# The order of the turned pixels in a Fourier layer on one NeuronCore: turned by one instruction or by two, read in strides or in a row

## The chip, the core and the metric

The kernel runs on one core of a Trainium2 chip. The metric is the device time of one execution in microseconds (us), taken on that core. Three runs are shown; their median is what the prediction is about.

## The reference

The first and longest part is a tower of four Fourier layers over 64 images of 64 by 64 pixels. After a first linear map to 32 channels, each layer does

```
x_ft = rfft2(x)                                          # over both axes of the image
out  = einsum('bixy,ioxy->boxy', x_ft[:, :, :20, :20], w)  # 20 x 20 modes, 32 -> 32 channels
x1   = irfft2(out, padded with zeros to 64 x 33)
x2   = einsum('bchw,oc->bohw', x, cw) + cb
x    = gelu(x1 + x2)
```

and two small linear maps with a gelu between them bring the last layer's result to one value a pixel. Behind the tower stand an attention block and a mixture of 16 experts over the same tokens, both with a layer norm ahead. The change touches neither.

## The kernel before

Everything is float32. The kernel is written engine by engine, with semaphores between the engines; the order of the instructions in the program is the order on each engine. TensorE does all Fourier transforms as matmuls with constant tables.

Each layer (0 to 3) has two stages. First `mix` (L324) multiplies the 400 kept modes of all 64 images by the layer's weights and leaves the result in `mixed`. Then a loop goes over the 64 images (`image_loop`, L181; two images ahead of the loop, 60 in it, two behind it). For image v in layers 0 to 2, TensorE does in each pass:

- `inverse_h` (L391): 32 matmuls (64 instructions in the trace, as each float32 matmul stands in it twice) turn `u_sb` back along h and add into `x_ps`.
- `inverse_w` (L354) of the next image, from `tt` into `u_ps`. `tt` is loaded from `mixed` by two DMAs of SyncE (L210).
- `forward_w` (L415) of the image before the last, from `y_sb`.
- `convolve` (L380; in layer 0 L369, from the raw pixels) of the next image, from `x_in` into `x_ps`. `x_in` has two buffers; SyncE loads the next but one image into a buffer as soon as this step has read it (`load_x`, L213 to L222).
- `forward_h` (L405) of the image before, from `x_turned` into four banks of PSUM (`y_ps`).

ScalarE applies gelu to `x_ps` and writes `b_buf` (L514), stores `b_buf` to memory (L535, with `x_dram` called x_pixels in the trace), and copies the new spectrum (L519). VectorE (called DVE in the trace) does three turns an image, all with its transpose, which exchanges partitions and elements within blocks of 32 by 32: `turn_y` (L630, from `y_ps` to `y_sb`, two instructions), `turn_u` (L617, from `u_ps` to `u_sb`), and `turn_x` (L623, from `b_buf` to `x_turned`, one instruction over 1024 elements of every partition, both sides read and written in a row). `x_turned` has two buffers, `x_turned[0]` and `x_turned[1]`, halves of the tile x_turned_g.

Within one partition, `x_turned` holds the pixels in the order y, t, k, c, b (y is the half of 512 elements; t goes to 8, k to 2, c to 16, b to 2). `forward_h` wants, for each half of the bank, one value of k, and inside it the order c, t, b. So its matmul reads two adjacent elements, jumps 64 elements for the next t, and so on: a pattern that the trace writes as [2,8,16]. Its 16 matmuls of 256 columns use tiles of the array of 32 rows by 64 columns, eight of them side by side. `convolve` from layer 1 on uses tiles of 64 by 64, four side by side, with 512 columns read in a row.

In layer 3 there is no `forward_h` and no `turn_x`; two further matmul steps and their gelus stand in their place.

Of the kernel before, what the change touches and what calls it, by code (L numbers as in the profile page):

```python
# [81 lines left out]
def token_tower(nc, x_rows, x_cols, dft, mix_w, conv_w, conv_b, first_w, fc0_w, fc0_spec, fc1_w, fc1_b, fc2_w, fc2_b,  # L82
# [14 lines left out]
    with ExitStack() as ctx:  # L97
        def sb(name, shape, dt=f32):
            return ctx.enter_context(nc.sbuf_tensor(name, shape, dt))

        def sem(name):
            return ctx.enter_context(nc.semaphore(name))
# [4 lines left out]
        b_buf = [sb(f"b_buf{u}", [128, 1024]) for u in range(2)]  # L107
        x_turned_g = sb("x_turned_g", [128, 2048])
        x_turned = [x_turned_g[:, u * 1024:(u + 1) * 1024] for u in range(2)]
# [56 lines left out]
        act_b, dve_x, pe_y, dve_y = (sem(n) for n in ("act_b", "dve_x", "pe_y", "dve_y"))  # L166
# [6 lines left out]
        def after(eng, s, n):  # L173

            eng.wait_ge(s, n + 1)
# [96 lines left out]
        def _(pe):  # L272
# [123 lines left out]
            def forward_h(v, u):  # L396

                after(pe, dve_x, v + 1)
                after(pe, act_s, v)
                pe.sem_inc(passed, 1)  # L400
                for hh in range(2):
                    for q in range(4):
                        for y in range(2):
                            src = x_turned[u][q * 32:(q + 1) * 32, y * 512:(y + 1) * 512]
                            last = mm(y_ps[q][y * 64:(y + 1) * 64, :], fwd_h[hh][q * 32:(q + 1) * 32, :],  # L405
                                      src.rearrange("p (t k c b) -> p k c t b", t=8, k=2, b=2)[:, hh],
                                      start=hh == 0, stop=hh == 1, skip_group_check=True)
                last.then_inc(pe_y, 1)

# [28 lines left out]
            for layer in range(LAYERS):  # L438
# [5 lines left out]
                def layer_pass(i, half, u):  # L444
                    v = v0 + i
                    inverse_h(v)
                    if not at(i, GI - 1):
                        inverse_w(v + 1, parity, 1 - u, layer * (GI // 2) + half + 1 + u)
                    if not at(i, 0, 1):
                        forward_w(v - 2, parity)  # L450
                    if not at(i, GI - 1):
                        convolve(v + 1, layer, 1 - u, layer * (GI // 2) + half + 1 + u)
                    if not at(i, 0):
                        forward_h(v - 1, 1 - u)
# [15 lines left out]
                if layer < LAST:  # L470
                    image_loop(pe, layer_pass, UNROLL[layer])
                    forward_w(v0 + GI - 2, parity)
                    forward_h(v0 + GI - 1, 1)
                    forward_w(v0 + GI - 1, parity)
                else:
                    image_loop(pe, last_pass, UNROLL[layer])
                    fc1(GI - 1, 0, 1)
                    fc2(GI - 2, 0)
                    fc1(GI - 1, 1, 1)
                    fc2(GI - 1, 1)  # L480
                    after(pe, dve_h, GI)
# [84 lines left out]
        def _(dve):  # L566
# [53 lines left out]
            def turn_x(v, u):  # L620

                after(dve, act_b, v + 1)
                dve.transpose(x_turned[u][:, :], b_buf[u][:, :]).then_inc(dve_x, 1)  # L623

            def turn_y(v):

# [12 lines left out]
            for layer in range(LAYERS):  # L639
                v0 = layer * GI  # L640
                mix_evac(layer)
                turn_u(v0)

                def layer_pass(i, half, u):
                    v = v0 + i
                    if not at(i, 0, 1):
                        turn_y(v - 2)
                    if not at(i, GI - 1):
                        turn_u(v + 1)
                    turn_x(v, u)  # L650

                def last_pass(i, half, u):
                    v = v0 + i
                    if not at(i, GI - 1):
                        turn_u(v + 1)
                    if not at(i, 0, 1):
                        keep_h(i - 2)

                if layer < LAST:
                    image_loop(dve, layer_pass, UNROLL[layer])  # L660
                    turn_y(v0 + GI - 2)
                    turn_y(v0 + GI - 1)
                else:
                    image_loop(dve, last_pass, UNROLL[layer])
                    keep_h(GI - 2)
                    keep_h(GI - 1)
# [648 lines left out]
```

## Time and profile before

| what | value |
|---|---|
| median of three runs | 1966.76 us (1960.74 to 1967.13) |
| the profiled execution's own time | 1964.08 us |
| its span | 1962.3 us |
| TensorE busy in the span | 1708.9 us (87%) |
| VectorE busy | 1123.8 us (57%) |
| ScalarE busy | 698.7 us (36%) |
| DMA mean over the span | 137 GB/s |
| mean granted clock of TensorE | 0.912 of full |

The span is from the first to the last instruction of the profiled execution. The image loops of layers 0, 1 and 2, the only places with the changed instructions, lie roughly at 108 to 438, 492 to 801 and 849 to 1159 us from the span's start. In the rows below a stretch is given in the same way. PE is TensorE's matmuls, PEld its weight loads, and SPq and ACTq are DMA issues of SyncE and ScalarE.

### The profile page before, as it was taken

Reading aid. Unit: us, or ns where it says so; the run is one execution under the profiler, and the core shown is the slowest. Engines: PE = TensorE matmul, PEld = TensorE weight load, DVE = VectorE, ACT = ScalarE, POOL = GpSimd, SP = SyncE. Lnnn points to the kernel's source line nnn. Section 1 sums busy time; section 2 is a strip of 40 time slices with the busy share of each in tenths; the row PEclk is TensorE's granted clock in tenths of the full one; section 3 lists DMA queues with packets and bytes.
Section 4 is the critical chain, followed back from the end, with each engine's and each line's share of the span. In section 5 each row is a group of like instructions: output and inputs, shape, how many; then the busy total and the mean of one; then the engine's idle time right before and its main releaser. Section 6 shows DMA issues by size and latency. Waiting matters only on the chain. (4 is left out here: it accounts for less than half of the span.)

```text
span 1962.3 us, 99037 instructions
## 1 busy us (share of the span) xinstructions
PE 1708.9 (87%) x44176; PEld 993.9 (51%) x44176; DVE 1123.8 (57%) x1715; ACT 698.7 (36%) x903; POOL 91.2 (5%) x76
## 2 busy tenths in 40 slices
PE   6869999996799999859999989999999558686867
PEld 4746666665355555635555556334333244444343
DVE  4447777772578778437777763333333255464645
ACT  1312332331133333213333323555655325252534
POOL 0000000000000000000000000000000004040404
PEclk9979999997899999879999989999999859595959
DMA  5154434442577677366776752333333200000000
GB/s 173 60 211 140 137 131 141 137 147 103 214 244 251 242 248 246 108 244 233 245 245 242 252 177 72 119 120 126 120 118 120 86 1 1 11 0 11 0 5 5
DMA packets 106293, 269.16 MB, mean 137 GB/s; under 512 B 19198, under 2 KB 50623, under 8 KB 106080
## 3 DMA queue, kind: packets, MB, share of 16 engines
q1 hardware_dynamic: 71712, 140.36, 21.2%
q10 hardware_dynamic: 34496, 127.57, 18.6%
q8 instruction: 66, 1.08, 0.2%
q14 instruction: 19, 0.16, 0.0%
HBM read 138.91 MB, written 102.76 MB: 123 GB/s over the span
## 5 line engine op out<-in xcount | busy, mean ns | idle before, releaser
L514 ACT ACTIVATE b_buf<-ps 128x1024 f32<-128x1024 f32 x256 | 261.8, 1023 | 656.1 <-PE ps L391 652.6
L617 DVE STREAM_TRANSPOSE u_sb<-ps 128x1024 f32<-128x1024 f32 x256 | 320.1, 1250 | 271.5 <-PE ps L354 271.5
L391 PEld LDWEIGHTS ps<-consts,u_sb 64*64 64x64 f32 x16384 | 273.4, 136 | 139.5 <-issue 139.3
L630 DVE STREAM_TRANSPOSE y_sb<-ps 128x512 f32<-128x512 f32 x384 | 252.2, 695 | 157.9 <-PE ps L405 157.9
L391 PE MATMUL ps<-consts,u_sb 64*64 64x64 f32 x16384 | 299.3, 222 | 8.8 <-DVE u_sb L617 6.2
L405 PE MATMUL ps<-x_turned_g,consts 32*64 32x256 f32 x6144 | 258.9, 432 | 6.1 <-issue 6.1
L354 PE MATMUL ps<-tt,consts 64*64 64x256 f32 (+1 forms) x2048 | 219.6, 448 | 45.7 <-DMA tt<-mixed 45.5
L623 DVE STREAM_TRANSPOSE x_turned_g<-b_buf 128x1024 f32<-128x1024 f32 x192 | 231.1, 1204 | 2.5 <-ACT b_buf L514 2.5
L380 PE MATMUL ps<-x_in,conv_sb 64*64 64x512 f32 x1536 | 212.6, 619 | 11.6 <-DVE mixed L606 2.7
L405 PEld LDWEIGHTS ps<-x_turned_g,consts 32*64 32x64 f32 x6144 | 123.6, 135 | 144.5 <-issue 113.3
L415 PEld LDWEIGHTS ps<-consts,y_sb 128*32 128x32 f32 x7680 | 90.7, 113 | 127.4 <-DVE y_sb L630 120.3
L426 PE MATMUL ps<-b_buf,fc_sb 64*64 64x512 f32 x1024 | 140.1, 608 | 2.6 <-issue 2.6
L519 ACT ACTIVATE spec<-ps 128x200 f32 (+1 forms) x192 | 100.6, 524 | 87.6 <-PE ps L415 87.6
L415 PE MATMUL ps<-consts,y_sb 128*32 128x40 f32 x7680 | 114.8, 207 | 15.4 <-DVE y_sb L630 9.7
L637 DVE TENSOR_SCALAR y_sb<-ps,fc2b_sb 128x512 f32<-128x512 f32 x64 | 48.0, 750 | 104.5 <-PE ps L435 104.5
L369 PE MATMUL ps<-x_in,comb 64*64 64x64 f32 x4096 | 91.6, 226 | 14.9 <-PE ps L369 10.9
L1008 ACT ACTIVATE relu<-bank,b_sb 128x512 f32<-128x512 f32 x128 | 81.8, 685 | 63.9 <-PE bank L919 63.8
L338 PE MATMUL ps<-mixw,spec 128*32 128x128 f32 x3200 | 95.0, 283 | 3.6 <-issue 2.8
L541 ACT ACTIVATE spec<-ps,fc1b_sb 128x1024 f32<-128x1024 f32 x64 | 71.3, 1114 | 69.8 <-PE ps L426 69.8
L819 POOL TENSOR_TENSOR z_sb<-z_sb,weighed 128x512 f32<-128x512 f32 x64 | 82.0, 1281 | 294.8 <-DVE weighed L1191 294.2
L338 PEld LDWEIGHTS ps<-mixw,spec 128*32 128x32 f32 x3200 | 92.9, 115 | 5.3 <-issue 4.0
L541 ACT ACTIVATE x_turned_g<-ps,fc1b_sb 128x1024 f32<-128x1024 f32 x64 | 71.3, 1114 | 68.1 <-PE ps L426 68.1
(142 smaller groups left out, 1347.5 us busy)
## 6 DMA issues: line engine op xcount, KB each, us to landing
x_pixels<-b_buf ACTq DMA_DIRECT2D x192, 512.0 KB, 6.0
x_in<-x_pixels SPq DMA_DIRECT2D x192, 512.0 KB, 7.6
mixw<-in_mix_w ACTq DMA_DIRECT2D x40, 640.0 KB, 9.5
tt<-mixed SPq DMA_DIRECT2D x256, 60.0 KB
tt<-mixed SPq DMA_DIRECT2D x256, 40.0 KB
x_in<-in_x_cols SPq DMA_DIRECT2D x64, 64.0 KB, 3.6
x_a<-in_x_rows SPq DMA_DIRECT2D x16, 192.0 KB, 3.9
h_tokens<-y_sb SPq DMA_DIRECT2D x128, 8.0 KB
```

What stands on the lines that cost most here:

```text
L338: last = mm(ps[j * 32:(j + 1) * 32, bank, n * 128:(n + 1) * 128], spec[:, mode, j // 2, j % 2 * 32:(j % 2 + 1) * 32], mixw[:, mode, :], st ...
L354: last = mm(u_ps[cols, k, 0:n], inv_w[parity][rows, cols], tt[u][rows, 0:n], start=True, stop=True, skip_group_check=True)
L380: last = mm(x_ps[y * 64:(y + 1) * 64, x, :], conv_sb[x * 64:(x + 1) * 64, layer, :], x_in[u][x * 64:(x + 1) * 64, y * 512:(y + 1) * 512], ...
L391: last = mm(x_ps[x * 64:(x + 1) * 64, y, t * 64:(t + 1) * 64], u_sb[y * 64:(y + 1) * 64, t * 128 + x * 64:t * 128 + (x + 1) * 64], inv_h[y ...
L405: last = mm(y_ps[q][y * 64:(y + 1) * 64, :], fwd_h[hh][q * 32:(q + 1) * 32, :], src.rearrange("p (t k c b) -> p k c t b", t=8, k=2, b=2)[: ...
L415: last = mm(s_ps[j * 32:(j + 1) * 32, k * 40:(k + 1) * 40], y_sb[:, k * 128 + j * 32:k * 128 + (j + 1) * 32], fwd_w[parity], start=True, s ...
L426: last = mm(g_ps[y * F1F:(y + 1) * F1F, x, :], fc1_sb[x * 64:(x + 1) * 64, k, :], b_buf[u][x * 64:(x + 1) * 64, y * 512:(y + 1) * 512], st ...
L514: act.activation(b_buf[u][:, :], x_f, ACT.Gelu).then_inc(act_b, 1)
L541: act.activation(g_sb[u][:, 2 * k:2 * k + 2, :].rearrange("p a b -> p (a b)"), g_f, ACT.Gelu, bias=fc1b_sb[:, :]).then_inc(act_g, 1)
L617: dve.transpose(u_sb[:, :].rearrange("p (x o b) -> p o x b", o=C, b=2), u_ps.rearrange("p k (n o q) -> p o (k n) q", o=C, q=4)).then_inc(d ...
L623: dve.transpose(x_turned[u][:, :], b_buf[u][:, :]).then_inc(dve_x, 1)
L630: last = dve.transpose(y_sb[:, :].rearrange("p (k c q) -> p c k q", c=C, q=4)[:, n * 16:(n + 1) * 16], ps[:, 2 + 4 * n:4 + 4 * n, 0:256].r ...
```

## The change

The order inside `x_turned` becomes y, k, c, t, b, so that what `forward_h` reads for one k and one y is 256 elements in a row. The pattern that a transpose of all 1024 elements would need has one dimension too many, so `turn_x` is written as two instructions, one for each y. They read `b_buf` in a row as before and write pairs of elements: 16 elements apart within a block.

```
@@ forward_h
-                            src = x_turned[u][q * 32:(q + 1) * 32, y * 512:(y + 1) * 512]
+                            src = x_turned[u][q * 32:(q + 1) * 32, y * 512 + hh * 256:y * 512 + (hh + 1) * 256]
                             last = mm(y_ps[q][y * 64:(y + 1) * 64, :], fwd_h[hh][q * 32:(q + 1) * 32, :],
-                                      src.rearrange("p (t k c b) -> p k c t b", t=8, k=2, b=2)[:, hh],
+                                      src,
                                       start=hh == 0, stop=hh == 1, skip_group_check=True)
@@ turn_x
                 after(dve, act_b, v + 1)
-                dve.transpose(x_turned[u][:, :], b_buf[u][:, :]).then_inc(dve_x, 1)
+                for y in range(2):
+                    half = slice(y * 512, (y + 1) * 512)
+                    last = dve.transpose(x_turned[u][:, half].rearrange("p (k c t b) -> p t k c b", k=2, c=16, t=8),
+                                         b_buf[u][:, half].rearrange("p (t k c b) -> p t k c b", t=8, k=2, c=16))
+                last.then_inc(dve_x, 1)
```

On VectorE, two passes of the loop of layer 0 stand in this order before (L630 writes y_sb, L617 u_sb, L623 x_turned):

```order
 L630 STREAM_TRANSPOSE y_sb<-ps 128x16x8x4 x2
 L175 REGISTER_ALU x2
 L617 STREAM_TRANSPOSE u_sb<-ps 128x32x16x2
 L623 STREAM_TRANSPOSE x_turned_g<-b_buf 128x1024
 L175 REGISTER_ALU
 L630 STREAM_TRANSPOSE y_sb<-ps 128x16x8x4 x2
 L175 REGISTER_ALU
 L617 STREAM_TRANSPOSE u_sb<-ps 128x32x16x2
 L623 STREAM_TRANSPOSE x_turned_g<-b_buf 128x1024
```

and in this one after the change (the lines have moved: L625 is `turn_x`, L634 `turn_y`):

```order
 L634 STREAM_TRANSPOSE y_sb<-ps 128x16x8x4 x2
 L175 REGISTER_ALU x2
 L617 STREAM_TRANSPOSE u_sb<-ps 128x32x16x2
 L625 STREAM_TRANSPOSE x_turned_g<-b_buf 128x8x32x2 x2
 L175 REGISTER_ALU
 L634 STREAM_TRANSPOSE y_sb<-ps 128x16x8x4 x2
 L175 REGISTER_ALU
 L617 STREAM_TRANSPOSE u_sb<-ps 128x32x16x2
 L625 STREAM_TRANSPOSE x_turned_g<-b_buf 128x8x32x2 x2
```

Each pass has one transpose more at the same place, and nothing else has moved. On the other four engines the instructions and their order are those of before; only the read pattern of L405 differs.

## Rows read from the trace of the kernel before

**Rows 1.** The page's groups: line, engine, operation, names, count, busy, mean, idle before.

```profile
L617 DVE STREAM_TRANSPOSE u_sb<-ps 128x1024 f32<-128x1024 f32 x256 | 320.1, 1250 | 271.5 <-PE ps L354 271.5
...
L405 PE MATMUL ps<-x_turned_g,consts 32*64 32x256 f32 x6144 | 258.9, 432 | 6.1 <-issue 6.1
...
L623 DVE STREAM_TRANSPOSE x_turned_g<-b_buf 128x1024 f32<-128x1024 f32 x192 | 231.1, 1204 | 2.5 <-ACT b_buf L514 2.5
```

**Rows 2.** Timeline, a pass of layer 0: start, length (us), engine, line, count, idle.

```profile
334.78 1.20 DVE L623 STREAM_TRANSPOSE x_turned_g<-b_buf 128x1024 f32<-128x1024 f32 x1
...
335.48 1.27 PE L405 MATMUL ps<-x_turned_g,consts 32*64 32x256 f32 x32
...
336.68 1.16 PE L391 MATMUL ps<-consts,u_sb 64*64 64x64 f32 x64
336.81 1.32 DVE L630 STREAM_TRANSPOSE y_sb<-ps 128x512 f32<-128x512 f32 x2 [0.83 <-PE ps L405]
...
337.66 0.82 PE L354 MATMUL ps<-tt,consts 64*64 64x384 f32 x8
...
338.41 0.58 PE L415 MATMUL ps<-consts,y_sb 128*32 128x40 f32 x40
```

**Rows 3.** Timeline, a pass of layer 1.

```profile
667.29 1.09 PE L380 MATMUL ps<-x_in,conv_sb 64*64 64x512 f32 x8
...
668.31 1.31 PE L405 MATMUL ps<-x_turned_g,consts 32*64 32x256 f32 x32
668.43 0.33 SPq L219 DMA_DIRECT2D x_in<-x_pixels  x1
...
669.55 1.16 PE L391 MATMUL ps<-consts,u_sb 64*64 64x64 f32 x64
669.66 1.31 DVE L630 STREAM_TRANSPOSE y_sb<-ps 128x512 f32<-128x512 f32 x2 [0.47 <-PE ps L405]
...
672.07 1.09 PE L380 MATMUL ps<-x_in,conv_sb 64*64 64x512 f32 x8
```

**Rows 4.** Timeline, the same two steps late in two stages.

```profile
877.90 1.99 PE L380 MATMUL ps<-x_in,conv_sb 64*64 64x512 f32 x8
...
1167.74 2.01 PE L405 MATMUL ps<-x_turned_g,consts 32*64 32x256 f32 x32 [0.77 <-issue]
```

**Rows 5.** Windows: stretch, length, busy time of the five engines, granted clock, DMA.

```profile
877.90:879.90 2.00, 2.00 (x21) 0.39 (x21) 0.00 (x0) 0.52 (x1) 0.00 (x0) 0.50 0.44 174
1167.70:1169.80 2.10, 2.01 (x32) 0.96 (x32) 0.00 (x0) 0.00 (x0) 0.00 (x0) 0.50 0.00 0
669.50:674.20 4.70, 4.55 (x159) 2.49 (x152) 3.69 (x4) 1.55 (x2) 0.00 (x0) 1.00 0.67 239
335.40:340.50 5.10, 4.89 (x219) 3.40 (x210) 3.84 (x5) 1.56 (x2) 0.00 (x0) 1.00 0.41 138
```

**Rows 6.** Windows of L405 alone, 62 images each: PE busy, PEld busy, clock, DMA.

```profile
110.00:438.00 328.00, 81.34 (x1978) 39.10 (x1984) 0.98 0.41 141
508.00:801.00 293.00, 82.73 (x1984) 39.36 (x1984) 0.99 0.69 241
866.00:1159.00 293.00, 82.63 (x1984) 39.52 (x1984) 0.99 0.69 240
```

**Rows 7.** DVE's groups by form, 500 to 780 us.

```profile
L630 DVE STREAM_TRANSPOSE y_sb<-ps 128x512 f32<-128x512 f32 x114 | 74.9, 695 | 34.2 <-PE ps L405 34.2
```

**Rows 8.** Tile x_in, loads' times to landing: 660 to 720, 950 to 1050, 1300 to 1500.

```profile
DMA to landing us min/median/max: 7.8/8.1/8.5
...
DMA to landing us min/median/max: 7.8/8.2/8.4
...
DMA to landing us min/median/max: 3.4/3.6/4.1
```

**Rows 9.** Waits, 950 to 1150 us: who waited for whom, us, times, longest.

```profile
PE ps L380 <- DMA x_in<-x_pixels: 0.9, 5, 0.2
```

**Rows 10.** Timeline, behind the last image of layer 0.

```profile
440.73 1.25 DVE L623 STREAM_TRANSPOSE x_turned_g<-b_buf 128x1024 f32<-128x1024 f32 x1 [0.86 <-ACT b_buf L514]
```

## The prediction, made before the changed kernel was run

> **What bounds the kernel now.** I read the page's groups first, to see what the changed instructions cost in all; then the timeline of one pass of layer 0 and one of layer 1, to see who waits for whom; then windows by stage; and last the loads of x_in. All three changed pieces occur once an image in layers 0 to 2, so 192 times: the step L405 is busy 258.9 us, the turn L623 231.1 us [rows 1]. Nothing else can change directly.
>
> In layer 0 the bound is TensorE alone. A window of one pass, 5.10 us, has 4.89 us of matmul [rows 5], and each step starts a little before the one ahead has ended: L405 at 335.48 lasts 1.27, L391 starts at 336.68, L354 at 337.66, L415 at 338.41 [rows 2]. VectorE works 3.84 us of such a window and stands idle for 0.83 us ahead of L630, because L630 turns what L405 wrote [rows 2, 5]. DMA is at 138 GB/s, little against what comes later.
>
> In layers 1 and 2 a pass takes less, because L380 replaces the slower L369, but the pixels now come back from memory. From the L380 at 667.29 to that at 672.07 it is 4.78 us [rows 3]. TensorE has 4.55 us of matmul in a window of 4.70, so it looks like the bound again [rows 5]. But the loads of x_in tell another thing. The load issued at 668.43 fills the buffer that the L380 at 667.29 to 668.38 has just read, and it is wanted two images later. Two passes of 4.78 less the 1.14 from the start of L380 to the issue leave 8.4 us. The loads there take 8.1 in the median and 8.5 at most, and in layer 2 8.2 and 8.4; in layer 3, where nothing is stored, 3.6 [rows 3, 8]. So many loads land with almost nothing to spare, and the trace does show L380 waiting for x_in [rows 9], though only 0.9 us in five times; most such waits would hide in the gap that the weight loads have ahead of L380 anyway. I read layers 1 and 2 as bound by TensorE and by the transfers at once, within some 0.1 us an image.
>
> **The read of L405.** A matmul group in tiles costs what its busiest tile streams. L380 has four tiles and two instructions of 512 columns for each (8 in the trace), L405 has eight tiles and four instructions of 256 (32 in the trace): both put 1024 columns through each tile. L380 takes 1.09 us [rows 3]. L405 takes 1.27 and 1.31 in the two passes [rows 2, 3], and over 62 images of each layer 81.34 / 62 = 1.31, 82.73 / 62 = 1.33 and 82.63 / 62 = 1.33 us [rows 6]. The one reads in a row, the other in pairs 64 elements apart. The tile shape differs too, so I looked for a place where both run at the other level of the clock. At a granted clock of 0.50, that is at 1.2 GHz, L380 takes 1.99 us and L405 2.01 [rows 4, 5]. There the small tiles cost 0.02 us and nothing else. At 2.4 GHz the excess is 1.32 - 1.09 = 0.23. What appears only at the fast clock looks like a reader that can't fetch pairs quickly enough, not like the cost of more tiles or more weight loads. I take L405 in a row as 1.09 + 0.02 = 1.11 us, hence 0.21 us less an image where the clock is full. The bounds: nothing (the small tiles cost 0.2 at the fast clock for another reason), and 0.24 (the full 1.33 - 1.09).
>
> A rule of the Trainium skill speaks against this. "Advanced Engine Details and Errata", section SBUF Cachelines, has SBUF lines of 16 bytes and wants at least two hits on a line for full speed. The pair of 4-byte elements gives two hits, so by it the old pattern should already run at full speed, and the edit would save 0. Rows 3 and 4 speak for a loss all the same; the rule is one of the rivals below.
>
> **The turn in two instructions.** The trace has no 128x512 transpose from SBUF to SBUF. From below: half of L623's 1.204 us, so two cost 1.20 and nothing is lost. From above: two of L630, at 695 ns [rows 7], are 1.39; in the timeline the pair takes 1.31 to 1.32, since the second starts before the first has ended [rows 2, 3]. The pairs that are now written: L617 writes pairs too, 64 elements apart, and takes 1250 ns for 1024 elements, 46 ns over L623, which writes in a row [rows 1]; and it reads PSUM, which may be the reason for the 46. So strided pairs seem free on VectorE's write side. I take 1.31, which is 0.11 more an image, 0.11 x 192 = 21 us of work. It lies in the idle time ahead of L630: 0.83 us in layer 0 and 0.47 in layer 1 [rows 2, 3]. That cover gets shorter as L405 ends 0.21 earlier, and 0.47 - 0.21 - 0.11 = 0.15 remains. If it were gone, L630 would start late, and L415 waits for it: L630 ends at 338.13 and L415 starts at 338.41 in rows 2, so another 0.1 or 0.2 could be taken before TensorE is held. What reads the turned pixels is the L405 of the next pass, over 3 us later, so the later signal holds nobody. Only behind the last image of each layer, where gelu, L623, L405, L630 and L415 follow one another with nothing beside them [rows 10], the 0.11 counts: 3 x 0.11 = 0.3 us. There L405 runs at 0.50 of the clock [rows 5] and gets nothing back.
>
> **Where the 0.21 us ends.** In layer 0 every step up to the next L405 hangs on TensorE's own order or on ScalarE's gelu, which starts when L391 ends, so all of them move with it. The first and last images run at a slow clock, which leaves about 61 passes: 61 x 0.21 = 12.8 us.
>
> In layers 1 and 2 the loop of a load is: L380 reads the buffer, the issue follows, 8.1 to 8.5 us pass, L380 starts two images on. L405 is not in it. While loads bind, a shorter L405 only makes TensorE wait ahead of L380 or L354. Two passes can't be shorter than 1.14 + 8.1 + about 0.1 for the signal = 9.34, or 4.67 an image, if the landing time stays; over the windows of rows 6 a pass is 293 / 62 = 4.73. That is 0.06 an image, and where transfers saturate at 240 GB/s it is less. I take 0.025 x 124 = 3 us for both layers. The bounds: nothing, and 0.21 x 124 = 26 us if a quicker issue is served as quickly.
>
> Sum: 12.8 + 3 - 0.3 = 15.5 us. Against the profiled execution's own 1964.1 (span 1962.3 and 1.8 around it) that is 1948.6; against the median of the runs, 2.7 higher, 1951.3. I predict 1950.
>
> **Rivals.**
>
> A, the read was not the cost. By the rule of pairs, or because eight small tiles collide at the fast clock whatever they read, L405 stays at 1.32. Then 21 us of VectorE work are added under cover and 0.3 us outside it: 1967. Against it stands the equality at half clock; for it, that no matmul of this shape reads in a row in this trace. Chance 0.15.
>
> B, the transfers give way. The landing time of 8 us may be a queue that builds because TensorE lets it, with loads and stores finding each other in a worse order than they need. Then layers 1 and 2 gain 0.15 to 0.21 an image: 19 to 26 us more, 1966.8 - 13 - 22 = 1932. Against it: landing is already more than double that of layer 3 [rows 8]. Chance 0.12.
>
> C, slower: the strided write. If a transpose from SBUF is not held back by its source, a pair every 16 elements could halve its rate; two instructions then take 2.4 us, 1.2 more. In layers 1 and 2 VectorE becomes the bound: 1.31 + 1.25 + 2.4 = 4.96, less 0.1 for overlapping starts, is 4.86 against 4.73, so +0.13 to +0.25 an image with a wait for L354, 16 to 31 us over 124. In layer 0 a pass was 5.1 and becomes 4.89, just over VectorE's 4.86 but with its waits about 5.1: no gain. Total 1966.8 + 23 = 1990. It decides once the two turns cost over 0.47 - 0.21 = 0.26 us more, plus the 0.1 to 0.2 ahead of L415. L617 speaks against it. Chance 0.07.
>
> D, half the read's excess stays (collisions between tiles), L405 at 1.21: 6 us in layer 0 and 1 to 2 in the others, 1959. Chance 0.12.
>
> **Chances and range.** The forecast has 0.54. A change of under 0.3%, or 5.9 us, can't be told from none here. Faster: forecast, B and most of D, 0.76. Same: A and a little of D, 0.17. Slower: 0.07. The forecast's own range is 1945 to 1955. The range reaches toward A and D above and most of the way to B below: 1936 to 1964.
>
> **What would show it.** L405's group near 1.11 us an image and its wait-free length equal to L380's; the two turns together at 1.2 to 1.4 us; the pass of layer 0 shorter by 0.2, with VectorE's idle time ahead of L630 down from 0.83 to about 0.5; in layers 1 and 2 a pass of 4.65 to 4.73, idle TensorE ahead of L380 or L354, put down to x_in or tt, and loads that still take 8 us. I am wrong if L405 stays at 1.3, if layers 1 and 2 shorten like layer 0, or if L630 waits for nothing.

## The result, and the profile after

The changed kernel takes 1943.84 us in the median of four runs (1941.36 to 1949.66), the one before 1966.95 over its four. The ratio is 0.9888, 95% interval 0.9851 to 0.9925: about 22 us less. Against the bound of 0.3% it is clearly faster. The prediction said 1950, within 1936 to 1964; a gain of 16 to 17 us was foretold and one of 22 to 23 came. So the time lies inside the stated range, but 1 us outside the forecast's own range of 1945 to 1955.

The profiled execution took 1942.57 us, its span 1940.8. First the groups of the page, as in [rows 1]: line, engine, operation, names, count, then busy time and mean of one, then idle time ahead.

```profile
L625 DVE STREAM_TRANSPOSE x_turned_g<-b_buf 128x512 f32<-128x512 f32 x384 | 242.6, 670 | 2.5 <-ACT b_buf L514 2.5
L405 PE MATMUL ps<-x_turned_g,consts 32*64 32x256 f32 x6144 | 223.3, 395 | 6.5 <-issue 6.5
```

L405 is busy 223.3 us where it was 258.9, and a lone instruction takes 395 ns instead of 432. The turn L625 (once L623) is busy 242.6 us instead of 231.1. Here is a pass of layer 0, the counterpart of [rows 2]; columns are start, length, engine, line, names and count, and in brackets the idle time of the engine ahead of it:

```profile
329.33 1.26 DVE L625 STREAM_TRANSPOSE x_turned_g<-b_buf 128x512 f32<-128x512 f32 x2
...
330.03 1.12 PE L405 MATMUL ps<-x_turned_g,consts 32*64 32x256 f32 x32
...
331.08 1.16 PE L391 MATMUL ps<-consts,u_sb 64*64 64x64 f32 x64
331.26 1.32 DVE L634 STREAM_TRANSPOSE y_sb<-ps 128x512 f32<-128x512 f32 x2 [0.66 <-PE ps L405]
...
332.06 0.82 PE L354 MATMUL ps<-tt,consts 64*64 64x384 f32 x8
...
334.92 1.12 PE L405 MATMUL ps<-x_turned_g,consts 32*64 32x256 f32 x32
```

From one L405 to the next it is 4.89 us. Nothing else in the pass has changed: L391 still starts just before L405 ends, 1.05 us after its start, where it was 1.20. VectorE still waits, 0.66 us, ahead of its L634. In layer 0 this wait changes from image to image: its median over the layer went from 0.97 to 0.75 us.

A pass of layer 1, the counterpart of [rows 3]:

```profile
665.58 0.24 PEld L354 LDWEIGHTS ps<-tt,consts 64*64 64x64 f32 x8
...
666.54 1.06 SPq L210 DMA_DIRECT2D tt<-mixed  x2
...
666.93 1.09 PE L380 MATMUL ps<-x_in,conv_sb 64*64 64x512 f32 x8
...
667.95 1.12 PE L405 MATMUL ps<-x_turned_g,consts 32*64 32x256 f32 x32
...
669.00 1.16 PE L391 MATMUL ps<-consts,u_sb 64*64 64x64 f32 x64
669.27 1.31 DVE L634 STREAM_TRANSPOSE y_sb<-ps 128x512 f32<-128x512 f32 x2 [0.28 <-PE ps L405]
670.16 0.24 PEld L354 LDWEIGHTS ps<-tt,consts 64*64 64x64 f32 x8
670.19 0.86 PE L354 MATMUL ps<-tt,consts 64*64 64x384 f32 x8
...
671.51 1.09 PE L380 MATMUL ps<-x_in,conv_sb 64*64 64x512 f32 x8
...
674.74 0.24 PEld L354 LDWEIGHTS ps<-tt,consts 64*64 64x64 f32 x8
```

This pass takes 4.58 us. The gap to look at is between L391 and L354. Their matmuls start 0.98 us apart in layer 0, before [rows 2] and after (331.08 to 332.06 above); here it is 1.19 (669.00 to 670.19). TensorE waits there for `tt`. The view of waits hardly names it (0.2 us once between 520 and 780 us), since the last matmuls of L391 still run while the weight loads of L354 are held. It is seen in the landings, that is, in the semaphore's increments by which a load tells that its data has arrived: in 54 of 61 images of layer 1 and 55 of layer 2, L354 starts 0.135 us after the last landing of its `tt`, the shortest distance in either layer; before, in 7 and 15.

The loads of `tt` form a loop like that of `x_in`, and its terms can be read off. `tt` has two buffers. L354 starts at 665.58 and its buffer is issued anew at 666.54, 0.96 us later. From this issue to the last landing it takes 8.10 us, the median in both layers (8.05 to 8.12). The weight loads of L354 follow 0.10 us later, at 674.74. The sum is 9.16 us for two passes, or 4.58 for one, which is the pass that is measured.

By stage, from the starts of the first and last L391 of each layer in the two traces: layer 0 took 330.4 us and takes 319.1, layer 1 309.5 and 304.2, layer 2 309.8 and 303.3. That is 11.3 + 5.3 + 6.6 = 23.2 us; all stages that the change does not touch are 1.7 us longer together, and 23.2 - 1.7 is the 21.5 us by which the spans differ. The mean pass, without the first dozen and the last of each layer, went from 5.08 to 4.89, from 4.66 to 4.58 and from 4.69 to 4.58.

### The profile page after: what moved, and what is told of

It is laid out like the page before. It is cut to its first block and busy times, and to the rows that moved or that the text cites. A ratio compares the mean times of both kernels' runs of the same rounds, so it can differ in the third digit from the quotient of the medians.

```text
span 1940.8 us, 99229 instructions
## 1 busy us (share of the span) xinstructions
PE 1688.2 (87%) x44176; PEld 996.7 (51%) x44176; DVE 1135.2 (58%) x1907; ACT 698.4 (36%) x903; POOL 90.9 (5%) x76
## 5 line engine op out<-in xcount | busy, mean ns | idle before, releaser
L617 DVE STREAM_TRANSPOSE u_sb<-ps 128x1024 f32<-128x1024 f32 x256 | 320.1, 1251 | 291.8 <-PE ps L354 291.8
L391 PEld LDWEIGHTS ps<-consts,u_sb 64*64 64x64 f32 x16384 | 272.1, 136 | 123.0 <-issue 123.0
L634 DVE STREAM_TRANSPOSE y_sb<-ps 128x512 f32<-128x512 f32 x384 | 252.4, 695 | 101.2 <-PE ps L405 98.6
L391 PE MATMUL ps<-consts,u_sb 64*64 64x64 f32 x16384 | 298.1, 222 | 9.9 <-DVE u_sb L617 6.6
L354 PE MATMUL ps<-tt,consts 64*64 64x256 f32 (+1 forms) x2048 | 222.2, 453 | 50.8 <-DMA tt<-mixed 47.0
L625 DVE STREAM_TRANSPOSE x_turned_g<-b_buf 128x512 f32<-128x512 f32 x384 | 242.6, 670 | 2.5 <-ACT b_buf L514 2.5
L405 PE MATMUL ps<-x_turned_g,consts 32*64 32x256 f32 x6144 | 223.3, 395 | 6.5 <-issue 6.5
L380 PE MATMUL ps<-x_in,conv_sb 64*64 64x512 f32 x1536 | 211.1, 617 | 4.1 <-DVE mixed L606 2.7
L405 PEld LDWEIGHTS ps<-x_turned_g,consts 32*64 32x64 f32 x6144 | 116.6, 134 | 132.7 <-issue 113.9
```

The source lines that it names most:

```text
L354: last = mm(u_ps[cols, k, 0:n], inv_w[parity][rows, cols], tt[u][rows, 0:n], start=True, stop=True, skip_group_check=True)
L380: last = mm(x_ps[y * 64:(y + 1) * 64, x, :], conv_sb[x * 64:(x + 1) * 64, layer, :], x_in[u][x * 64:(x + 1) * 64, y * 512:(y + 1) * 512], ...
L391: last = mm(x_ps[x * 64:(x + 1) * 64, y, t * 64:(t + 1) * 64], u_sb[y * 64:(y + 1) * 64, t * 128 + x * 64:t * 128 + (x + 1) * 64], inv_h[y ...
L617: dve.transpose(u_sb[:, :].rearrange("p (x o b) -> p o x b", o=C, b=2), u_ps.rearrange("p k (n o q) -> p o (k n) q", o=C, q=4)).then_inc(d ...
L625: last = dve.transpose(x_turned[u][:, half].rearrange("p (k c t b) -> p t k c b", k=2, c=16, t=8), b_buf[u][:, half].rearrange("p (t k c b ...
L634: last = dve.transpose(y_sb[:, :].rearrange("p (k c q) -> p c k q", c=C, q=4)[:, n * 16:(n + 1) * 16], ps[:, 2 + 4 * n:4 + 4 * n, 0:256].r ...
```

## The experiments

### One half of the change at a time

In the first run L405 reads in a row, and `turn_x` is the single instruction of before:

```
                 after(dve, act_b, v + 1)
-                for y in range(2): ...                     # the two instructions
+                dve.transpose(x_turned[u][:, :], b_buf[u][:, :]).then_inc(dve_x, 1)
```

> L405 reads 256 elements in a row as after the change, but the turn is the one instruction of before, so the pixels reach the matmuls in a wrong order. Theory (the whole gain comes from the read): L405 takes 1.12 us an image as after the change (1.31 to 1.33 before), the pass of layer 0 is 4.89 us, passes of layers 1 and 2 are 4.58, and the total is that of after, 1944, within 3 us. Rival (the new order of the writes helps too, or costs under cover): the total differs from 1944 by over 5 us, and VectorE's 1.20 against 1.26 us for the turn shows in the pass of a layer.

Measured: 1946.17 us in the median, ratio 0.9893 (0.9863 to 0.9922), the ratio of the whole change. The group of L405 over 520 to 780 us in it, columns as above:

```profile
L405 PE MATMUL ps<-x_turned_g,consts 32*64 32x256 f32 x1824 | 63.8, 387 | 0.0
```

63.8 us for 57 images, 1.12 each. The passes were 4.89, 4.58 and 4.58 us. As far as the runs can tell, the whole gain is in the read.

In the second run the turn is the new one and L405 reads as before:

```
-                            src = x_turned[u][q * 32:(q + 1) * 32, y * 512 + hh * 256:y * 512 + (hh + 1) * 256]
+                            src = x_turned[u][q * 32:(q + 1) * 32, y * 512:(y + 1) * 512]
-                                      src,
+                                      src.rearrange("p (t k c b) -> p k c t b", t=8, k=2, b=2)[:, hh],
```

> The turn is the new one in two instructions, but L405 reads in pairs 64 elements apart as before, so the pixels reach the matmuls in a wrong order. Theory (the turn costs 0.06 us an image, all of it in VectorE's idle time): L405 stays at 1.31 to 1.33 us, the passes are those of before (5.10, 4.67, 4.69), and the total is that of before, within 3 us. Rival (the strided writes disturb TensorE's reads or hold VectorE): L405 above 1.36 us or the total over 1970.

Measured: 1962.45 us, ratio 0.9986 (0.9972 to 1.0000), so the turn costs nothing that can be measured. Its groups, 520 to 780 us:

```profile
L405 PE MATMUL ps<-x_turned_g,consts 32*64 32x256 f32 x1760 | 73.0, 428 | 0.0
L625 DVE STREAM_TRANSPOSE x_turned_g<-b_buf 128x512 f32<-128x512 f32 x110 | 69.9, 674 | 0.0
```

L405 stays at 73.0 / 55 = 1.33 us. VectorE pays 2 x 0.67 less the overlap, 1.27 us for the pair against 1.20 (1.26 in the changed kernel), and the wait ahead of L634 swallows it.

### Is it the pairs or the small tiles?

The prediction inferred from two steps at half clock that the tiles are innocent. This run tests it at the full clock: L380, which has four big tiles, reads its pixels in pairs.

```
-  x_in[u][x * 64:(x + 1) * 64, y * 512:(y + 1) * 512], start=True, ...
+  x_in[u][x * 64:(x + 1) * 64, y * 512:(y + 1) * 512].rearrange("p (t c b) -> p c t b", t=8, b=2), start=True, ...
```

> The kernel after the change, but L380 (layers 1 to 3, four tiles of 64x64, 512 columns) reads x_in in pairs 64 elements apart instead of in a row, so its result is wrong. Theory (the pairs alone are slow at the full clock, whatever the tiles): L380's 1.09 us become 1.30 to 1.35 in layers 1 to 3, and a lone instruction's 589 ns become 640 to 700. Rival (the pairs are slow only with eight small tiles, as twice as many readers collide): L380 stays within 0.03 of 1.09 us.

Measured, timeline of layer 1:

```profile
644.32 1.30 PE L380 MATMUL ps<-x_in,conv_sb 64*64 64x512 f32 x8
645.55 1.12 PE L405 MATMUL ps<-x_turned_g,consts 32*64 32x256 f32 x32
```

L380 goes from 1.09 to 1.30 us, L405 beside it reads in a row and stays at 1.12. The pairs do it, with big tiles as with small ones.

The other side of the argument is the half clock, where the prediction compared L405 in pairs with L380 in a row. Now each can be compared with itself. These are L405 in a row, behind layer 2 of the changed kernel, and L380 in pairs, early in layer 2 of this run:

```profile
1147.06 2.02 PE L405 MATMUL ps<-x_turned_g,consts 32*64 32x256 f32 x32 [0.76 <-issue]
```

```profile
865.17 1.99 PE L380 MATMUL ps<-x_in,conv_sb 64*64 64x512 f32 x8
```

The granted clock is 0.50 at both. In [rows 4] L405 took 2.01 in pairs and L380 1.99 in a row. At half clock the pattern makes no difference to either.

The whole kernel took 1961.63 us, in a single run. Its passes of layers 1 and 2 are 4.63 us in the median, only 0.05 above the changed kernel's, although L380 takes 0.21 more. So TensorE had time to spare in the changed kernel's 4.58.

### Which patterns are slow?

Two runs on the kernel before, with another pattern of 256 columns in each layer:

```
-  src.rearrange("p (t k c b) -> p k c t b", t=8, k=2, b=2)[:, hh],
+  (src.rearrange("p (t k c b) -> p k c t b", t=8, k=2, b=4)[:, hh],     # layer 0
+   src.rearrange("p (t k c b) -> p k c t b", t=8, k=2, b=1)[:, hh],     # layer 1
+   src.rearrange("p (n k b) -> p k n b", k=2, b=2)[:, hh])[layer],      # layer 2
```

> The kernel before with three other read patterns in L405, 256 columns each, so wrong pixels: in layer 0 runs of four elements with jumps of 64, in layer 1 single elements with jumps of 32 (one element from each 128 bytes), in layer 2 pairs with jumps of 4 (each pair in the next 16 bytes). Pairs with jumps of 64 took 1.31 to 1.33 us in all three layers before, a row takes 1.12. Theory A (what costs is the number of elements taken at each place, whatever the distance): fours near 1.12 us, singles well above 1.33 (1.6 to 2.2), near pairs 1.3 as the far pairs. Theory B (what costs is the distance jumped): near pairs 1.12, fours still over 1.2. Theory C (any pattern that isn't a row costs the same): 1.3 in all three.

The expectation misstates one pattern: the single elements of layer 1 lie 64 elements apart, as the pairs and the fours do, not 32. Timeline, one L405 of layers 0, 1 and 2:

```profile
302.04 1.12 PE L405 MATMUL ps<-x_turned_g,consts 32*64 32x256 f32 x32
...
704.03 2.35 PE L405 MATMUL ps<-x_turned_g,consts 32*64 32x256 f32 x32
...
1003.30 1.16 PE L405 MATMUL ps<-x_turned_g,consts 32*64 32x256 f32 x32
```

With jumps of 64 elements, runs of four cost what a row costs, pairs 0.19 to 0.20 more, and single elements over twice as much (median 2.39 us). But pairs with jumps of 4 take 1.16. So theory A fails on the near pairs and B on the fours; C fails on both. Run length and distance both matter. The whole kernel took 2021.43 us with these patterns. The second run, 1943.76 us in all, looks at the distance:

```
+  src.rearrange("p (m k c b) -> p k c m b", m=(64, 32, 16)[layer], k=2, b=2)[:, hh],
```

> The kernel before with L405 reading pairs at other distances, so wrong pixels: jumps of 8 elements in layer 0, 16 in layer 1, 32 in layer 2. Measured so far: a row 1.12 us, jumps of 4 1.16, jumps of 64 1.31 to 1.35. Theory (the cost of a pair grows with how many places of a bank the pattern comes back to): a rise with distance, 1.16 to 1.2 at 8, 1.2 to 1.3 at 16 and 1.3 at 32. Rival (only adjacent 16-byte lines are nearly free, anything farther costs the same): 1.31 to 1.35 at all three. Second rival (64 is special): 1.16 at all three.

```profile
302.75 1.17 PE L405 MATMUL ps<-x_turned_g,consts 32*64 32x256 f32 x32
...
639.77 1.12 PE L405 MATMUL ps<-x_turned_g,consts 32*64 32x256 f32 x32
...
1042.52 1.16 PE L405 MATMUL ps<-x_turned_g,consts 32*64 32x256 f32 x32
```

The medians over a layer are 1.18 us at jumps of 8, 1.12 at 16 and 1.15 at 32, against 1.31 to 1.32 at 64. Each of these patterns ran in one layer only; the old pattern differed by 0.01 between the three. There is no rise with distance; my theory falls, and the second rival (64 is special) is closest, with 0.03 to 0.06 us at 8 and 32 that it doesn't explain. Two facts say that more than the pattern of one reader counts: in layer 0 of the kernel before, L405 took 1.35 us for even images and 1.27 for odd ones, so the buffer or what runs beside it seems to matter, and in the changed kernel both take 1.12. What in the memory makes 64 bad for pairs stays open.

### What bounds layers 1 and 2 now?

The changed kernel was run again, to compare with the two runs after it:

> The changed kernel itself, on the same chip as the two that follow, to compare with. 1944 us, within 5; passes of layers 1 and 2 at 4.58 us, with TensorE waiting for tt ahead of L354.

Measured: 1942.24 us, ratio 0.9880 (0.9857 to 0.9903), and passes of 4.58 us again. In both traces of it nearly every pass from the fifteenth image to the last but one takes 4.54 to 4.62 us.

The landings suggest how a transfer can bind while the DMA engines together move 250 GB/s in the mean and are busy 0.72 of the time. Of the 16 increments that a load of `x_in` gives in the changed kernel, 12 come 3.6 to 4.2 us after the issue (medians of their places in the order), the next two at 4.3 and 4.9 and the last two at 7.7 and 7.8. A few of the DMA engines are late, two of them above all. And a load of `tt` gives 3 landings, not 16. The Trainium skill, "DMA: Bandwidth & Descriptors", section "Why a DMA increments its semaphore by 16 and not by 1", says that such a DMA uses as many engines as the largest number up to 16 that divides the slowest dimension of both sides, and that the sequencer writes the increments of the others at once. The source of a `tt` load has two partitions in its slowest dimension and the destination 40: two engines. One early write and two engines make the 3 landings that the trace has. So the remedy to try is to split by source partition, 20 rows each:

```
-  sp.dma_start(tt[i % 2][rows:rows + 2 * MODES, 0:n],
-               mixed[i:i + GI + 1:GI, :, part, :].rearrange("r k a c -> r k (a c)")).then_inc(ld_tt[i % 2], 16)
+  for r in range(2):
+      sp.dma_start(tt[i % 2][rows + r * MODES:rows + (r + 1) * MODES, 0:n],
+                   mixed[i + r * GI:i + r * GI + 1, :, part, :].rearrange("r k a c -> r k (a c)")).then_inc(ld_tt[i % 2], 16)
...
-  pe.wait_ge(ld_tt[u], loads * 32)
+  pe.wait_ge(ld_tt[u], loads * 64)
```

> The changed kernel, with each of the two loads of tt per image split into two, one for each source partition, so four DMAs of 20 rows from one partition each instead of two of 40 rows from two partitions. Same bytes. The landings show that 12 of the 16 increments of a 512 KB load of x_in come after 3.3 to 4 us and the last four after 4.5 to 8 us, and that a load of tt gives only 3 landings where x_in gives 16. Theory (each tt load uses few of the 16 engines, and these set the pass in layers 1 and 2): x_in lands in 4 to 5.5 us, TensorE no longer waits for tt or x_in, and the passes of layers 1 and 2 fall from 4.58 to 4.38 to 4.42 us, which TensorE or VectorE then bounds: 22 us less, 1920 to 1926. Rival (the transfers are bound by bytes a second, 250 GB/s): the pass stays at 4.55 to 4.6 and the total at 1944. Second rival (VectorE binds at once): 4.45 to 4.5, 1930 to 1936.

Measured: 1933.78 us, ratio 0.9834 (0.9812 to 0.9855). The trace has 10.9 landings for a load of `tt`; 11 follow from ten engines by that rule. `x_in` lands in 4.4 and 4.1 us (medians of layers 1 and 2), and the median pass is 4.42. But the mean pass stays at 4.66 and 4.70: one pass in six or so is late by 0.7 us or more (most by under 1.6, one by 2.8), and some by less. What TensorE waits for is `x_in`, as the waits between 950 and 1120 us say (us in total, times, longest):

```profile
PE ps L381 <- DMA x_in<-x_pixels: 9.1, 10, 1.8
```

The queue of SyncE shows the cause (start, length, queue, line, DMA, count):

```profile
640.18 0.42 SPq L220 DMA_DIRECT2D x_in<-x_pixels  x1
640.64 4.20 SPq L211 DMA_DIRECT2D tt<-mixed  x4
644.94 0.41 SPq L220 DMA_DIRECT2D x_in<-x_pixels  x1
645.73 4.07 SPq L211 DMA_DIRECT2D tt<-mixed  x4
```

The four issues hold the queue for over 4 us of a pass of 4.42. In the changed kernel two took 1.06 us. So the next load of `x_in` is not issued 1.14 us after the start of `convolve`, as in the changed kernel, but 3.8 to 3.9 us after it in the median, and up to 5.2. It lands sooner than before, but it leaves late. The mechanism was right, and over half of its gain was lost to a queue that I had counted as free: 8.5 us came of the 22 expected. The kernel before with the same split:

> The kernel before with the same split of the loads of tt. Theory: TensorE alone bounds layers 1 and 2 then, at 4.61 us a pass as in the undisturbed passes of before, against 4.67 and 4.69 in the mean: 124 x 0.07 = 9 us less than before, 1956 to 1960, so that the change of the read, made on top of it, is worth 35 us in all (1958 to 1923) and no longer 23. Rival (bytes a second): no gain, 1967.

Measured: 1953.10 us, ratio 0.9946 (0.9925 to 0.9966), with the same full queue, so it says little more than that `tt` held the kernel before too.

Then only the 384-column load was split, and the other left whole:

```
+  parts = [slice(i, i + 1), slice(i + GI, i + GI + 1)] if part is EVEN else [slice(i, i + GI + 1, GI)]
+  step = 2 * MODES // len(parts)
+  for r, src in enumerate(parts):
+      sp.dma_start(tt[i % 2][rows + r * step:rows + (r + 1) * step, 0:n],
+                   mixed[src, :, part, :].rearrange("r k a c -> r k (a c)")).then_inc(ld_tt[i % 2], 16)
...
+  pe.wait_ge(ld_tt[u], loads * 48)
```

> The changed kernel with only the 384-column load of tt split by source partition; the 256-column load stays one DMA of 40 rows. With both loads split, an undisturbed pass of layers 1 and 2 took 4.42 us, but each of the four issues then held SyncE's queue for 0.97 us in the mean against 0.51 for an unsplit one (4 x 0.97 + 0.42 = 4.3 us of a pass of 4.42), and one pass in six or so came 1 to 1.5 us late, waiting for x_in. Theory (those late passes come from SyncE's queue being full): three issues take 2 x 1 + 0.5 + 0.4 = 2.9 us, the late passes go, nearly all passes of layers 1 and 2 take 4.42 to 4.45 us, and the total is 1922 to 1928. Rival (the transfers themselves stall, whoever issues them): the late passes stay and the total is 1930 to 1938. Second rival (one unsplit load is enough to hold the busiest engines): all passes at 4.5 to 4.58, 1938 to 1944.

Measured: 1914.53 us in the median of six (1910.00 to 1920.46), ratio 0.9741 (0.9716 to 0.9766), below the range that I gave and the fastest version of the study. All passes of layers 1 and 2 behind the first dozen but the last take 4.42 us to within 0.01. `x_in` lands in 5.0 us in the median where the changed kernel has 7.8, and is issued 2.1 us after the start of `convolve` in the median and 3.1 at most: SyncE's issues hold the queue for 2.9 us of a pass, not for 4.2. Two of the last rows of its waits between 950 and 1100 us (who waited for whom, us in total, times, longest):

```profile
PEld ps L394 <- issue: 13.1, 34, 0.4
...
DVE y_sb L637 <- PE ps L408: 9.5, 34, 0.4
```

No DMA stands in any row of that view: TensorE bounds the stage, and VectorE still waits 9.5 / 34 = 0.28 us an image ahead of `turn_y`. The windows of L391's operand u_sb show the pace, 520 to 760 us, first in the changed kernel and then in this one (length, PE busy, PEld busy, DVE busy, clock, DMA share, GB/s):

```profile
520.00:760.00 240.00, 60.42 (x3328) 53.27 (x3328) 66.28 (x53) 1.00 0.72 249
```

```profile
520.00:760.00 240.00, 62.74 (x3460) 55.34 (x3460) 67.53 (x54) 1.00 0.80 260
```

54 images in 240 us instead of 52, at 260 GB/s instead of 249. Bytes a second were not the limit. Last, the same split on the kernel before:

> The kernel before with the 384-column load of tt split by source partition, as in the 1915 us version, but the turn and the read of before. Theory (with the transfers out of the way TensorE alone bounds all three layers, so the read is worth its full 0.20 us in each): passes of layers 1 and 2 at 4.61 to 4.64 us, total 1955 to 1960, so the change of the read made on top of it is worth 40 to 45 us. Rival (before was bound by the transfers about as much as the changed kernel was): passes of 4.5 us or less, total under 1945.

Measured: 1946.72 us in the median of six, ratio 0.9902 (0.9881 to 0.9924). The passes are as expected, 4.62 and 4.62, so TensorE alone bounds them. The total is 8 us below the range that I gave. A part of this is that the first dozen images of a layer, where transfers pile up most, gain too: layers 1 and 2 take 303.0 and 303.7 us in the profiled execution, 6.4 and 6.1 less than before, where the steady passes alone would give 2 to 4. That execution was the slowest of the six (1953.72 us), so where the rest comes from isn't shown. On top of this version the change of the read is worth 0.9741 / 0.9902, 1.6% or 32 us. Over the three loops of the two traces it is 38 us (332.7, 303.0 and 303.7 to 318.8, 293.5 and 289.1), which may be too much, as one of the two traces is of so slow an execution. Without the split, the change of the read is worth 22.

## Why the prediction was right, and where it missed

**The read.** L405 was put at 1.11 us and is 1.12. The saving in the steady passes is 0.19 us and not 0.21, as L405 took 1.31 there: the 1.33 of [rows 6] includes the images at the slow clock. The argument, that two steps with as many columns a tile cost the same at half clock and not at full clock, held, and the run with pairs in L380 shows it: 1.09 to 1.30 at the full clock, 1.99 in both patterns at half.

**The rule of pairs.** The Trainium skill, "Advanced Engine Details and Errata", section SBUF Cachelines, wants two hits on a line of 16 bytes. Pairs with jumps of 16 elements agree with it (1.12 us), those with jumps of 4, 8 and 32 nearly (1.15 to 1.18), and single elements at half speed (2.39) as well. Pairs with jumps of 64 elements, the pattern of this kernel, do not: 1.31 to 1.32. There the measurement decides. Rival A fell.

**The turn.** I took 1.31 us for the two, and they take 1.26. The cover held: over all steady passes the idle time ahead of `turn_y` went from 0.97 to 0.75 us in the median in layer 0 and from 0.53 to 0.18 in layer 1, where I had 0.15 left. Two instructions that write pairs cost 0.06 us more than one that writes in a row. The runs don't tell how much of this is the pairs and how much the second instruction, but it is far below the 1.2 us that rival C needs, so C fell.

**Layer 0.** 12.8 us were expected, and 11.3 came over the loop. The steady pass shrank by 0.19 us against 0.21, as much as L405.

**Layers 1 and 2: the term that was mis-sized.** I put it at 3 us and measured 5.3 + 6.6 = 11.9. The 8.9 us between the two, less 1.5 that layer 0 fell short and 1.7 by which the other stages were longer, are the 6 us between forecast and result. The step that failed is that two passes can't be shorter than 1.14 + 8.1 + 0.1 us, so 4.67 an image, and that the gain is less still where transfers saturate at 240 GB/s. The first half gives a floor from the median landing of the stretches in which loads were latest. It was set against 293 / 62 = 4.73, a mean with the slow first images in it; the steady passes before were at 4.66 and 4.69 already, so this floor left them nothing to gain, and they went to 4.58. After the change `x_in` lands in 7.8 us in both layers, and its loop alone would allow (1.14 + 7.8 + 0.1) / 2 = 4.5. The second half took 240 GB/s for a limit: the changed kernel moves 249 and the version with the split 260. What binds is the other load, `tt`, on few engines: its loop of 0.96 + 8.10 + 0.10 us for two passes gives the 4.58. Before the change it landed in 8.0 and 8.3 us in the median of layers 1 and 2, as late as `x_in`, and the rows that I had chosen were all of `x_in`. That transfers take part of the gain was right: TensorE could do 4.42, and 0.16 us an image, 20 us over 124 images, are lost to them. The signs that were named say the same: a pass of 4.65 to 4.73 was foretold, and 4.58 is neither that nor the 0.19 less of layer 0, but about half of the way. That the total still lies in the stated range is owed to the room left for rival B, and not to this step. Rival B, all of the gain in all layers, is wrong for this kernel, and comes true with the split.

Why `tt` needs a steady 8.10 us after the change, while before its landings drifted between 7.4 and 8.5 and the passes between 4.55 and 4.96 (one of 5.30), is not shown by any run. One reading is that in lock-step loads and stores always meet in the same order; it was not tested.

**The end of a layer.** The 0.3 us foreseen there is too small to be seen among stages that differ by up to 3 us from trace to trace.

## What to carry to other kernels

When two groups of matmuls stream as many columns through each tile, compare their times at both levels of the clock: in this kernel a difference at the fast one alone came from how the operand was read. Let the engine that has idle time rearrange the data, at the write, so that the bound engine reads in a row or in runs of four. Ahead of pricing a gain in a stage with transfers, look at the landings of every load in it, not only the largest, and count them: a load that gives 3 landings instead of 16 uses few engines, and splitting it helped here until its issues filled the issuing queue.

## What the runs showed of the hardware that was not expected

A float32 moving operand read as single elements 64 apart takes 2.39 us where a row takes 1.12; pairs at the same distance take 1.31 to 1.32, fours 1.12; pairs take 1.16, 1.18, 1.12 and 1.15 us at jumps of 4, 8, 16 and 32 elements. At 1.2 GHz the pairs cost nothing: L405 takes 2.01 us in pairs and 2.02 in a row, L380 1.99 in both.

The time that an issue holds SyncE's queue depends on how the DMA is cut: 0.51 us for 40 rows from two partitions, and for 20 rows from one, with four of them in a pass, 0.97 in the mean (0.74 in the median, the longest over 2). That is more time for half the bytes.
